# Spare bf16 products on TensorE ahead of 57 steps of a four-layer conditioned transformer, with new merge orders

### Which function is being tuned?

```python
# layer 0: linear attention
xn = layer_norm(x, norm_g, norm_b)
q, k, v = xn @ Wq + bq, xn @ Wk + bk, xn @ Wv + bv        # softmax(q) over d, softmax(k) over tokens
y = einsum('bnhd,bhdl->bnhl', q, einsum('bnhd,bnhl->bhdl', k, v))
scale, shift = split(silu(cond) @ emb_W + emb_b, 2)
x = x + cond * (silu(layer_norm(y, sn_g, sn_b) * (1 + scale) + shift) @ out_W + out_b)
# layers 1 and 2: adaptive layer norm, softmax attention, MLP
sh1, sc1, g1, sh2, sc2, g2 = split(silu(cond) @ Wc + bc, 6)
x = x + g1 * (attention(modulate(ln(x), sh1, sc1)) @ Wo + bo)
x = x + g2 * (gelu(modulate(ln(x), sh2, sc2) @ W1 + b1) @ W2 + b2)
# layer 3: the same shape with RMS norms and no gates; each linear is
def bitlinear(x, w, b): return act_quant(x) @ weight_quant(w).T + b   # 8-bit rows, ternary weights
```

### What was edited?

`SPARE` names 57 steps of TensorE and how many spare products each gets, 237 in all. A spare product multiplies the 128x128 matrix of ones, read as bf16, with itself (256 columns) and writes the first 256 columns of the bank that the step is about to overwrite. It is issued after the wait for that bank and ahead of the waits for the step's inputs. Nothing reads its result. The wait for the matrix of ones moves to the start of TensorE's list. The five merge orders are others; the steps themselves, their arithmetic and their transfers are the same.

```diff
 TURNS_BY_ENGINE = {
-    "PE": ("0020021021102000221010012100212121010101110211010011000210112200012000100210101100011220101010120210001122101001101002"
-           "0011102202010020000220000111111100211220210111111010121021001011111020020010010100000110110111100011101101101111111110"
-           "02000001011101100111002001111"),
+    "PE": ("2000021011021010212010202012020211011111100010100001011011202000122200100201101010110220212101202101000101101210100102"
+           "0001100011122010200000110222120101020011011011211101211000111020110021002010101100001001112011100111100101110001111111"
+           "10100000111112001011010100111"),
...
+SPARE = {
+    (0, 0, "XT", 0): 7, (0, 0, "K", 0): 6, (0, 0, "V", 0): 4, (2, 1, "E", 1): 2, (0, 0, "CTX", 1): 3, (0, 0, "Y0", 0): 5,
+    (1, 0, "QT", 0): 2, (1, 0, "CTX", 0): 7, (1, 0, "CTX", 1): 1, (0, 0, "O", 0): 3, (1, 0, "XU", 0): 2, (1, 0, "O", 0): 2,
...
+    (0, 2, "YT", 0): 8, (0, 2, "O", 0): 5, (1, 2, "Q", 0): 8, (2, 3, "E", 0): 5, (1, 2, "YT", 0): 1, (2, 3, "W", 2): 1,
+    (0, 2, "M1", 3): 1, (1, 2, "XU", 0): 1, (0, 3, "SCV", 0): 1, (0, 3, "T", 0): 3, (0, 3, "S", 2): 1, (0, 3, "T", 1): 10,
+    (0, 3, "PV", 0): 21, (1, 3, "XT", 0): 2, (1, 3, "SC", 0): 1, (1, 3, "SCV", 0): 1, (1, 3, "Q", 0): 1,
+    (1, 3, "T", 0): 21, (0, 3, "YT", 0): 2, (1, 3, "PV", 0): 5, (1, 3, "T", 2): 1, (1, 3, "T", 3): 4, (1, 3, "PV", 2): 1,
+    (1, 3, "YT", 0): 14, (1, 3, "O", 0): 1, (0, 3, "F1", 0): 6, (0, 3, "F1", 2): 7, (1, 3, "XU", 0): 2,
+    (1, 3, "F1", 0): 10, (1, 3, "F1", 1): 2, (1, 3, "F1", 2): 9, (0, 3, "HT", 1): 9, (0, 3, "HT", 3): 3,
+}
...
+        ones_b = ones[:, :].bitcast(BF16)
...
+                def spare(s, l, stage, i):
+
+                    for _ in range(SPARE.get((s, l, stage, i), 0)):
+                        nc.tensor.matmul(bank(s, l, stage, i)[:, 0:2 * P], ones_b[:, 0:P], ones_b, start=True, stop=True)
+
+                pe.wait_ge(consts_set, 1)
+
                 def prep(l, stage, i):
                     if stage == "NORM":
-                        pe.wait_ge(consts_set, 1)
                         pe.wait_ge(norm_loaded, 16)
...
                     if stage == "S":
                         for u in (JOINT * i, JOINT * i + 1):
                             wait_free(pe, s, l, stage, u)
+                        spare(s, l, stage, JOINT * i)
                     elif stage != "M2" and not (stage == "PV" and i % JOINT):
                         wait_free(pe, s, l, stage, i)
+                        spare(s, l, stage, i)
```

More of the change, by code:

```diff
@@ L100 @@
 TURNS_BY_ENGINE = {
-    "PE": ("0020021021102000221010012100212121010101110211010011000210112200012000100210101100011220101010120210001122101001101002"
-           "0011102202010020000220000111111100211220210111111010121021001011111020020010010100000110110111100011101101101111111110"
-           "02000001011101100111002001111"),
-    "ACT": ("2000202100111002022011010001111012202110002120110011102010021001102020000121011002211020011120111100020101020100101210"
-            "0101020002000202002110011121012011101111211000112102021010010111110001020110021020001100111102011111100101011111200101"
-            "01010110011001011001110101110"),
@@ L107 @@
[L107 to L112, removed]
@@ L113 @@
-    "SP": ("1210210100002020012011221112101201020200000000001000011111122200000022002022020000111111111110002011111111211112220022"
-           "1120000001000001101100200201001201202120111211112111111111101110011110110100000111111120000000000000001011111111121111"
-           "11111111000000000000000001112"),
+    "PE": ("2000021011021010212010202012020211011111100010100001011011202000122200100201101010110220212101202101000101101210100102"
+           "0001100011122010200000110222120101020011011011211101211000111020110021002010101100001001112011100111100101110001111111"
+           "10100000111112001011010100111"),
@@ new lines @@
+    "ACT": ("2001000211002000111201202101111102200002121110100110201022002110200001010120001211011020211220011001200000101121101011"
+            "0200010011120100020010221201200011020111111121110001010102002111100001201111100022000100110101111100201111011012010111"
+            "10100011110100001111100001111"),
+    "DVE": ("0202101020101000100112222010120220111101121100200210201100101100010020012100010002010021101221112102110010000202000000"
+            "1101110112210100100102201102201012012111001111121012100011001001112112020000011011012000011111010010111100110101111100"
+            "11001011102010011110011001101"),
@@ new lines @@
+    "POOL": ("0020002101102121012002022010202110111111100010102002100101102010210002211110000010110220212101201001001011201210100102"
+             "0001100101212012000000112022120101022001011102111110101100111210210001002010101100000020000001111111111110100111111010"
+             "00100020011111111111010100111"),
+    "SP": ("2222102221022121202220000020000222001101110110202101111211111211100000112000020000020111011000010111102200121021010021"
+           "0012022000200220020000111111121111111111011110001101002111111111111000000000100000000111100000000101111111110100000110"
+           "00011100111111111000001001111"),
```

### Where does the old version spend its time?

How to read it: one execution, slowest core, us unless ns; L and a number is a source line. 1 busy time by engine, 2 the same in 40 slices (tenths; PEclk the granted TensorE clock), 3 DMA queues, 4 the chain that set the end, 5 groups by cost and what they waited for, 6 DMA issues and landing times.

```text
span 280.3 us, 4464 instructions; the slowest of 8 cores (271.2 to 280.3 us)
## 1 busy us (share of the span) xinstructions
PE 231.6 (83%) x1676; PEld 173.2 (62%) x1676; DVE 180.1 (64%) x405; ACT 125.4 (45%) x210; POOL 55.1 (20%) x60
## 2 busy tenths in 40 slices
PE   2799958577999899999786889998885978965863
PEld 0558426455767488887664666887764756851442
DVE  4686954957368804524596766578569458489992
ACT  2142030107465342227775387643389353524651
POOL 4312032323000371220003111124102300124000
PEclk9999995979799999999895999999996555665699
DMA  3974477459900004999406000180006100000011
GB/s 102 238 259 80 64 106 217 148 119 264 292 5 2 1 12 72 254 272 318 182 0 214 11 4 0 32 249 33 0 0 105 48 2 0 2 0 1 0 36 41
DMA packets 7623, 26.55 MB, mean 95 GB/s; under 512 B 1257, under 2 KB 2161, under 8 KB 6266
## 3 DMA queue, kind: packets, MB, share of 16 engines
q1 hardware_dynamic: 7506, 26.06, 34.5%
q0 software_dynamic: 96, 0.20, 0.5%
HBM read 25.47 MB, written 0.79 MB: 94 GB/s over the span
## 4 chain that ended last, share of the span: by engine, by line
PE 32%; issue 20%; DMA 16%; DVE 13%; ACT 7%; POOL 7%; SPq 4%; ACTq 0%; DVEq 0%; POOLq 0%
DMA region<-in_raw 8%; PE bankY L467 7%; PE bankD L467 6%; PE bankS L639 4%; DMA w<-mods 4%; PE bankY L610 3%; PE bankT L600 3%; PE bankS L591 2%; POOL mod_rows L837 2%; PE bankT L467 2%; DMA mods<-mod_rows 2%; DMA xs<-in_x 2%; DVE xm L927 2%; POOL xs L898 2%; DVE abs_sum L993 2%
## 5 line engine op out<-in xcount | busy, mean ns | idle before, releaser
L890 POOL TENSOR_TENSOR rstd<-var_eps,minus_half 128x2 f32<-128x2 f32 x16 | 12.7, 794 | 116.7 <-DVE var_eps L1027 115.5
L639 PE MATMUL bankS<-w,k_heads 128*128 128x256 f32 x128 | 31.1, 388 | 0.0
L639 PEld LDWEIGHTS bankS<-w,k_heads 128*128 128x128 f32 x128 | 24.3, 195 | 3.5 <-issue 0.3
L898 POOL TENSOR_TENSOR xs<-xs,mod 128x512 f32<-128x512 f32 x14 | 19.6, 1398 | 29.1 <-DVE xm L939 15.3
L600 PE MATMUL bankT<-squares,probs 128*128 128x128 f32 x96 | 19.0, 331 | 7.4 <-ACT probs_t L781 3.6
L600 PEld LDWEIGHTS bankT<-squares,probs 128*128 128x128 f32 x96 | 13.3, 169 | 11.8 <-issue 6.2
L773 ACT ACTIVATE probs<-probs 128x512 f32<-128x512 f32 x24 | 14.7, 627 | 11.7 <-DVE probs L1148 11.5
L781 ACT COPY probs_t<-bankT 128x512 f32<-128x512 f32 x24 | 13.9, 578 | 13.0 <-PE bankT L600 12.9
L610 PEld LDWEIGHTS bankY<-v_heads,probs_t 128*64 128x64 f32 x384 | 15.4, 159 | 6.4 <-issue 5.4
L467 PE MATMUL bankD<-w_att,x_t 128*128 128x256 f32 x64 | 17.9, 429 | 0.7 <-issue 0.7
L610 PE MATMUL bankY<-v_heads,probs_t 128*64 128x34 f32 x384 | 18.0, 245 | 0.2
(11 more groups left out here) (194 smaller groups left out, 477.2 us busy)
## 6 DMA issues: line engine op xcount, KB each, us to landing
mod<-mods SPq DMA_DIRECT2D x12, 512.0 KB, 6.2
w<-in_w SPq DMA_DIRECT2D x4, 1024.0 KB, 12.3
region<-in_raw SPq DMA_DIRECT2D x4, 1024.0 KB, 14.7
region<-in_w_mod SPq DMA_DIRECT2D x2, 1536.0 KB, 13.9
w_att<-in_w_att SPq DMA_DIRECT2D x6, 256.0 KB, 7.8
w_att<-in_w_att SPq DMA_DIRECT2D x2, 768.0 KB, 11.8
w<-mods SPq DMA_DIRECT2D x8, 128.0 KB, 10.6
xs<-in_x SPq DMA_DIRECT2D x2, 256.0 KB, 4.2
```

What stands on the lines that cost most here:

```text
L639: ins = nc.tensor.matmul(banks[s, "S"][:, t * D:(t + 1) * D], hid[s][:, i % 2, j * GT + t * P:j * GT + (t + 1) * P], w2[l][:, f, :], start ...
L890: signal(nc.gpsimd.tensor_tensor(rstd[s][:, :], var_eps[s][:, :], minus_half[:, :], ALU.pow), rstd_ready[s], n)
L898: signal(nc.gpsimd.tensor_tensor(xs[s][:, :, :], xs[s][:, :, :], mod[s][h][:, 3:4, :].to_broadcast([P, TT, D]), ALU.add), bias_added[s], b ...
```

### What were the times without the change?

| | |
|---|---|
| time, median of 3 (lowest to highest) | 280.99 us (280.46 to 283.48) |
| profiled execution: its time | 282.05 us |
| its slowest core, span from first to last instruction | 280.3 us |
| spans of the eight cores | 271.2 to 280.3 us |
| mean granted TensorE clock of the eight cores | 0.861 to 0.896 |
| TensorE busy (matmul) | 231.6 us, 83% |
| VectorE busy | 180.1 us, 64% |
| ScalarE busy | 125.4 us, 45% |

### What did the forecast say?

TensorE was taken to bound much of the kernel, running at 1.2 GHz after waits. 281 us less 11 for the regained clock, plus 3 for spares on the path, nothing for new orders, gave 273 us, range 265 to 283.

### Did it help?

Faster: a run takes 6.3% less time than it did.

| | before | after |
|---|---|---|
| time, median (lowest to highest) | 281.82 us (280.46 to 283.48) | 263.87 us (263.53 to 264.52) |
| ratio after to before, 95% interval | | 0.9366 (0.9323 to 0.9408) |
| spans of the eight cores | 271.2 to 280.3 us | 258.7 to 261.8 us |
| mean granted clock of the eight cores | 0.861 to 0.896 | 0.980 to 0.992 |
| slowest core: span, TensorE busy, idle | 280.3, 231.6, 48.7 us | 261.8, 233.0, 28.8 us |

A forecast was written before the change was run, and what follows sets the result against it.

The forecast's parts named there:

- 22 us bound: Five stretches, three earlier plus 220 to 260 us: full TensorE clock everywhere would save half the 1.2 GHz busy time, 22 us at most.
- the clock will not be saved everywhere: Reason, with VectorE holding part of the path, for taking half of the 22 us: 11 us less.
- one product in ten: Spares ahead of input waits: those outlasting a wait delay their step; a tenth of about 32 us at full clock, 3 us.
- The slow case: Clock stays low 215 to 260 us, 13 us of spares land on the path, 4 us returned: 290 us; slower by over 1%: 0.14.

### Why was the prediction wrong?

**The outcome and its cause.** 273 us was forecast (265 to 283) and 263.9 us measured: 8 us less than 281 was expected, and 17.9 us less than 281.8 came. Two causes add up. The new merge orders alone, with no spare product, gave 6.6 us (ratio 0.977, interval 0.963 to 0.991); the 237 spare products on top of them gave 11.3 us more. Taken the other way, the spares on the old orders gave 10.1 us (ratio 0.964) and the orders on top of them 7.7 us. The larger cause works through TensorE's clock: the cores' mean granted clock rose from 0.861-0.896 to 0.980-0.992, and with each spare cut from 256 columns to 8 it stayed at 0.869-0.888 and 7.5 us of the gain were gone (275.3 us).

**The step that failed: the new orders were counted as nothing.** They are 6.6 us alone and 7.7 us beside the spares, the larger part of the 9 us between forecast and measurement. Each figure is known to about 4 us, and both are clear of nothing. The profile ahead of the change could not give the size, but five whole new orders deserved a term and a wider range downward. At a high clock the orders shorten waits: with spares and the old orders TensorE idled 35.3 us of its slowest core's span, with the new orders 28.8 us. One wait of 2.7 us for the condition rows, near the start, goes with them. Which of the other changed places does most is not settled; no run moved one engine's order at a time.

**The clock: right in direction and about right in size.** Stretches at 1.2 GHz were to shorten by half of a 22 us bound, 11 us, at a price of 3 us: 8 us net. The spares brought 10.1 us net (7.0 to 13.3) on the orders for which that was reckoned. Two errors sit behind it. The bound was called the most, but it left out three stretches whose clock was below 1.00 as well: 60 to 80 us (18.57 us busy at 0.84), 120 to 140 us (18.21 at 0.95) and the last 21 us (12.39 at 0.90), by the same reckoning 5.1 us more, 27 us in all. And "the clock will not be saved everywhere" was too careful: a mean of 0.98 to 0.99 is nearly everywhere.

**Where it was won.** The bound laid 16.8 of its 22 us on the time behind 200 us, so its half was 8.4 us there and 2.7 us earlier. The last product of the last float32 MLP, near 200 us, is a landmark. By the means over the eight cores 7.9 us were won behind it, about as reckoned, and 8.0 us ahead of it, where the miss lies. The new orders alone take 4.2 us ahead of the landmark. Of the spares on top of them, the 93 ahead of layer 3 take 4.2 us ahead of it and next to nothing behind, the 144 of layer 3 take 6.1 us behind it.

Late, a faster TensorE is worth less than the time it saves, because other work takes its place in the chain that ended last. On the slowest core, behind the landmark TensorE's part of it fell from 34 to 22 us, 5.7 us of these being spares, while VectorE's rose from 17.5 to 21.8 us and ScalarE's stayed at 11 us. Pieces of the new kernel's chain (start, us, what), at the full clock:

```profile
245.43 1.14 DVE q_max L955
...
248.56 0.75 DVE probs L1204
249.34 0.63 ACT probs L829
249.97 1.17 ACT probs_t L833 x2
251.13 0.24 issue
251.37 1.03 PE bankT L480 x8
```

Among these pieces the eight bf16 products are the only ones that TensorE does.

**The price per product: mis-sized.** 237 spares were priced at 272 ns each, 64 us. That is the duration of one product from issue to end. Consecutive ones overlap: the row that gave 272 ns had 32 products in 4.1 us busy, 128 ns each. The 237 spares are 38.8 us busy. At the full clock 21 in a row took 2.47 us; less the 0.27 us of the last one that is 20 spacings of 110 ns. The Trainium skill, page "TensorE: Matmul & The Clock Gate", section "Back-to-back issue gap", gives columns over 2.4 plus 2.5 ns for the gap of an isolated product at the high clock, and says that streams of weight loads and products are spaced otherwise. For 256 columns its formula makes 109 ns, an estimate from that page; the row of 21 spares, each with a weight load, agrees within 1 ns.

That one product in ten would hit the path, 3 us, was a guess, and no run settles it for the first 237. Spares stand for 5 to 11 us in the chains of the new kernel's eight cores, which bounds their price from above, as the awaited input would have come a little later in any case. For a second 237 one in ten would have been wrong: they cost 11.6 us, about half of the 24.6 us that they add to the busy time, since most waits were full by then.

**The slow case** had the clock staying low from 215 to 260 us. It did fall, at 214 us, behind a 1.0 us wait; 21 spares in a row took 4.1 us there, most of it at 1.2 GHz, and from 218 us TensorE was at 2.4 GHz. The same page of the Trainium skill, section "What's actually happening", names 1.2 GHz as the level of an idle engine and 2.4 GHz as that of a busy one. The windows of this kernel show both levels, but not always with that cause as the profile counts busy time: before the change TensorE was busy for 5.00 of 5 us from 235 to 240 us and held 1.2 GHz, with its own float32 transposes and narrow products. What in the spares brings the clock back where these do not, beyond their 256 columns, is not shown: they differ in type as well.

### What carries over to other kernels?

Look at the granted clock by stretch before costing a TensorE-bound kernel. Where it is low although the engine is busy, wide spare products in a wait ahead of the step can pay: here 237 brought 10 to 11 us net, and 237 more cost 11.6 us, because the waits were full. Price a run of products by the spacing of their starts, not by the duration of one. When a change also brings a new order of issue, give that a term of its own: here it was worth 6.6 to 7.7 us beside the 10 to 11 us of the spares.

### What did the runs show of the hardware?

237 spare instructions with 8 columns left the clock where it was (0.869 to 0.888, against 0.878 to 0.903 with none), while 237 with 256 columns in the same places gave 0.980 to 0.992. TensorE can be busy by the profile for 5.00 of 5 us and be granted 1.2 GHz throughout, as in the kernel before from 235 to 240 us. And all eight cores can be granted 0.985 to 0.999 at once, with TensorE 92% busy on the slowest core, as with 474 spares:

```profile
PE 252.5 (92%) x2150; PEld 198.9 (73%) x2150; DVE 180.2 (66%) x405; ACT 125.4 (46%) x210; POOL 56.1 (21%) x60
```
